# A fused Mamba, attention and feed-forward block: attention stage and its last tile rebuilt

**Trace summary.** How to read it: one execution, slowest core, us unless ns; L and a number is a source line. 1 busy time by engine, 2 the same in 40 slices (tenths; PEclk the granted TensorE clock), 3 DMA queues, 4 the chain that set the end, 5 groups by cost and what they waited for, 6 DMA issues and landing times. The chain is left out here.

```text
span 676.4 us, 10725 instructions
## 1 busy us (share of the span) xinstructions
PE 543.6 (80%) x3436; PEld 424.7 (63%) x3436; DVE 563.3 (83%) x830; ACT 482.1 (71%) x926; POOL 496.3 (73%) x478
## 2 busy tenths in 40 slices
PE   5856987887898898879979886688987779988853
PEld 3324755576765667767756775567866468777741
DVE  3065999998999999889989979999884888998950
ACT  1346968999987999898899989799934344544222
POOL 2011899889989988999977999999892857777212
PEclk9987899999899999999999989898897898989775
DMA  5150533221353322243413143433111010100000
GB/s 146 39 148 1 156 99 105 95 83 50 125 157 94 94 95 71 63 151 119 137 47 102 64 119 110 130 110 100 58 48 31 1 47 2 32 17 19 29 16 31
DMA packets 43867, 53.11 MB, mean 79 GB/s; under 512 B 5346, under 2 KB 22948, under 8 KB 43812
## 3 DMA queue, kind: packets, MB, share of 16 engines
q1 hardware_dynamic: 42676, 52.41, 25.5%
q10 hardware_dynamic: 1136, 0.02, 0.1%
HBM read 47.70 MB, written 2.62 MB: 74 GB/s over the span
## 5 line engine op out<-in xcount | busy, mean ns | idle before, releaser
L446 POOL TENSOR_TENSOR hC<-h,c_all 128x512 f32<-128x512 f32 x255 | 341.1, 1360 | 55.2 <-issue 31.6
L1285 PE MATMUL p_y<-ident,hC 128*128 128x128 f32 x1024 | 161.0, 284 | 22.0 <-POOL hC L446 17.1
L622 ACT ACTIVATE dA<-delta,a_neg 128x512 f32<-128x512 f32 x256 | 168.3, 712 | 13.7 <-DVE h L914 13.4
L613 ACT ACTIVATE duB<-duT,b_tok 128x256 f32<-128x256 f32 x384 | 162.8, 498 | 2.5 <-PE p_tr L1271 2.4
L914 DVE TENSOR_TENSOR_SCAN h<-dA,p_tr 128x512 f32<-128x512 f32 x128 | 149.9, 1201 | 16.3 <-ACT dA L622 12.3
L914 DVE TENSOR_TENSOR_SCAN h<-dA,h_last,p_tr 128x512 f32<-128x512 f32 x128 | 155.9, 1260 | 4.9 <-POOL hC L446 3.9
L1285 PEld LDWEIGHTS p_y<-ident,hC 128*128 128x128 f32 x1024 | 123.6, 146 | 51.7 <-POOL hC L446 35.0
L1271 PE MATMUL p_tr<-ident,duB 128*128 128x128 f32 x768 | 121.6, 285 | 32.4 <-ACT duB L613 17.8
L1271 PEld LDWEIGHTS p_tr<-ident,duB 128*128 128x128 f32 x768 | 92.1, 146 | 70.6 <-issue 39.4
L1188 PE MATMUL p_a<-xnT,w_conv 128*128 128x512 f32 x128 | 64.0, 601 | 0.0
L857 DVE TENSOR_TENSOR p_tr<-z_exp,b_all 128x512 f32<-128x512 f32 x64 | 57.9, 905 | 0.0
(11 more groups left out here) (156 smaller groups left out, 868.3 us busy)
## 6 DMA issues: line engine op xcount, KB each, us to landing
c_all<-bc_scratch SPq DMA_DIRECT2D x128, 256.0 KB, 3.2
b_all<-bc_scratch SPq DMA_DIRECT2D x32, 256.0 KB, 3.6
x_in<-in_L_attn_a_x_dram SPq DMA_DIRECT2D x4, 512.0 KB, 4.8
x_res<-in_L_attn_a_x_dram SPq DMA_DIRECT2D x8, 256.0 KB, 4.3
xa<-xs SPq DMA_DIRECT2D x8, 256.0 KB, 2.7
out_dram<-ob SPq DMA_DIRECT2D x8, 256.0 KB, 2.3
h<-in_L_attn_a_conv_w_dram SPq DMA_DIRECT2D x1, 512.0 KB, 6.0
bc_scratch<-xdbl SPq DMA_DIRECT2D x4, 128.0 KB, 3.0
```

The source lines that it names most:

```text
L446: pool.tensor_tensor(hC[:, k, :], h[:, k, :], c_all[:, q % NC, :], ALU.mult).then_inc(s_hC, 1)
L613: last = nc.scalar.activation(duB[:, q % NQ, t, :], duT[:, first:first + DI], ACT.Copy, scale=b_tok[:, col:col + 1])
L622: nc.scalar.activation(dA[:, q % NQ, dt, :], delta[:, first:first + HALF], ACT.Exp, scale=a_neg[:, dt * NS + i:dt * NS + i + 1]).then_inc( ...
L1285: last = nc.tensor.matmul(p_yT[:, at:at + P], hC[:, k, t * P:(t + 1) * P], ident[:, :], is_transpose=True, start=(v % HU == 0 and t % 2 == ...
```

**Old kernel.**

| what | value |
|---|---|
| device time, median of 3 runs (range) | 677.3 us (673.77 to 677.31) |
| the profiled execution: its own time / its span | 678.12 us / 676.4 us |
| busy share: VectorE, TensorE, GpSimd, ScalarE | 83%, 80%, 73%, 71% |
| VectorE's first operation of tile 0's logits (L1068) starts | 523.92 us |
| the same operation of tile 7 | 635.87 us |
| 560 to 580 us, busy of 20 us: TensorE, VectorE, ScalarE, GpSimd; granted clock | 19.28, 17.94, 10.74, 14.35; 0.95 |
| 600 to 620 us, the same | 16.98, 17.36, 8.02, 16.04; 0.83 |
| 620 to 640 us, the same | 15.02, 18.80, 4.91, 8.99; 0.84 |
| 660 to 677 us, busy of 17 us, the same order | 5.19, 0.00, 3.43, 4.23; 0.53 |

**Reference program.**

```python
x = x + mamba(layernorm(x))
x = x + ffn(layernorm(x))          # tanh(((h @ weight) @ aux_weight1) @ aux_weight2 + bias)
x = x + attn_b(layernorm(x))
x = x + ffn(layernorm(x))
...
def attn_b(x, Wq, bq, Wk, bk, Wv, bv, Wo, bo, pos_emb):
    S, B, _ = x.shape                         # S = 4, B = 1024: attention runs over the 4 samples
    q, k, v = split_heads(x @ Wq + bq), split_heads(x @ Wk + bk), split_heads(x @ Wv + bv)   # 16 heads of 8
    attn_logits = jnp.einsum('hbsd,hbtd->hbst', q, k) * scale
    gates = jax.nn.sigmoid(attn_logits)
    pos = jnp.cumsum(gates[..., ::-1], axis=-1)[..., ::-1]      # at most 4
    logits_int = jnp.einsum('hbsd,dn->hbsn', q, pos_emb[0])
    # linear interpolation of logits_int between floor(pos) and ceil(pos)
    attn_logits = attn_logits + logits_ceil * w + logits_floor * (1.0 - w)
    attn = jax.nn.softmax(attn_logits, axis=-1)
    out = jnp.einsum('hbst,hbtd->hbsd', attn, v)
    return out @ Wo + bo
```

**Patch.** Attention reads x in place in `xs`; the copies to `xa` are gone. Tile 0's statistics are taken inside the last Mamba turn (after state unit 59), its rstd is computed there on GpSimd, and its transposition and its q and k projections go ahead of the rest of the last Mamba turn, through the banks of `p_a`. In that turn VectorE multiplies state units 61 and 63 by C (unit 63 alone before).

In the logits the "+1" of the gates moves from VectorE to ScalarE. The clamped pieces become `max(pos, 2m)` with second differences of the position embedding as factors, `pos` itself being the first piece; the four pieces and the score term lie side by side in `cl` and one `tensor_reduce` adds them, in place of three additions. The value products of a tile now stand ahead of the residual of the tile before. The feed-forward's bias is written to PSUM by ScalarE instead of by a TensorE product with a row of ones. The last tile's products, transpositions, output projection, residual, statistics, normalisation (on VectorE), feed-forward, tanh, sum (on VectorE) and store are in two halves of two samples each, through buffers and banks of their own.

```diff
+        ob_end = sb("ob_end", [P, NB, P])
+        x3_end = sb("x3_end", [P, NB, P])
+        xn_end = sb("xn_end", [P, NB, P])
+        xT_end = sb("xT_end", [P, NB * P])
+        ft_end = sb("ft_end", [P, NB * P])
...
+        o_end = (p_a[:, 0, :], p_y[:, 1, :])
...
+        HC_DVE = (61, 63)
...
-            for j in range(2, TT):
-                sp.wait_ge(c_xn[0], j - 1)
-                if j == TPH:
-                    sp.wait_ge(s_x2, 2 * NB)
-                load_x(j)
-                if j >= 6:
-                    store(j - 6)
-            for j in range(TT - 6, TT):
+            for j in range(TT - 1):
                 store(j)
-            sp.wait_ge(s_out, 16 * TT)
+            for part in range(2):
+                sp.wait_ge(c_out, TT + part)
+                sp.dma_start(of[:, 2 * part:2 * part + 2, TT - 1, :], ob_end[:, 2 * part:2 * part + 2, :]).then_inc(s_out, 16)
+            sp.wait_ge(s_out, 16 * (TT + 1))
...
-                    if prep or v < NU - 1:
+                    if prep or v not in HC_DVE:
                         pool.tensor_tensor(hC[:, k, :], h[:, k, :], c_all[:, q % NC, :], ALU.mult).then_inc(s_hC, 1)
...
+                    if not prep and v == AT["rstd3"]:
+                        attn_rstd(0, 0, first=True)
...
-                if begun(j, 1):
+                if j == 0:
+                    add_ffn(NB - 1, 1)
+                elif j < TT - 1:
                     attn_rstd(1, j - 1, first=(j == 1))
-                else:
...
-            attn_rstd(0, 0, first=True)
...
+            def power(a, tiles, count):
+                pool.wait_ge(c_vep[a], count)
+                pool.nop(nofuse=True)
+                pool.tensor_tensor(c_rstd[:, a, tiles], c_ve[:, a, tiles], neg_half[:, tiles], ALU.pow).then_inc(c_rs[a], 1)
+
             finish(TT - 3)
+            pool.wait_ge(c_xn[1], TT - 2)
+            power(1, slice(0, NB), TT - 1)
+            for part in range(2):
+                power(0, slice(2 * part, 2 * part + 2), TT + 1 + part)
             finish(TT - 2)
-            attn_rstd(1, TT - 1)
-            finish(TT - 1)
...
+                act.wait_ge(c_tn, j + 1)
+                nc.scalar.activation(g[:, :, :, :], g[:, :, :, :], ACT.Identity, bias=1.0).then_inc(c_th, 1)
+
+            def ffn_begin():
+                nc.scalar.activation(p_a[:, 1, :].rearrange("p (s c) -> p s c", c=DM), f_ball[:, :].unsqueeze(1).to_broadcast([P, NB, DM]),
+                                     ACT.Copy).then_inc(c_fb, 1)
...
                 nc.scalar.activation(ft[:, :], p_a[:, 1, :], ACT.Tanh).then_inc(c_tanh, 1)
+                if not ends(j, 2):
+                    act.wait_ge(c_tanh, j + 1)
+                    ffn_begin()
...
+            normalise3(0)
+            take_out(NB, "xT", xT3[:, 0, :], ACT.Copy)
+            take_out(NB, "q", qT[:, 0, :, :].rearrange("p s t -> p (s t)"), ACT.Identity, bias=bq_col[:, :])
+            take_out(NB, "k", kT[:, 0, :, :].rearrange("p s t -> p (s t)"), ACT.Identity, bias=bk_col[:, :])
             yt_out(NB, 2)
-            normalise3(0)
             yt_out(NB, 3)
-            turned(c_t1, xT3[:, 0, :], c_e1, 0)
-            qk_out(0)
             normalise3(1)
             base_out(0)
             gates(0)
-            turned(c_t1, xT3[:, 1, :], c_e1, 1)
+            turned(c_t1, xT3[:, 1, :], c_e1, 0)
             qk_out(1)
             normalise3(2)
             for j in range(TT):
                 act_step(j)
-            turned(c_t2, oT[:, :], c_e2, TT - 1)
-            normalise4(TT - 2)
-            turned(c_t3, xT4[:, :], c_e3, TT - 2)
...
+            def o_out(part):
+                act.wait_ge(c_t2, TT + part)
+                cols = slice(2 * part * P, (2 * part + 2) * P)
+                nc.scalar.activation(oT[:, cols], p_tr[:, 1 - part, cols], ACT.Copy).then_inc(c_e2, 1)
+
+            def xT_out(part):
+                act.wait_ge(c_t3, TT + part)
+                cols = slice(2 * part * P, (2 * part + 2) * P)
+                nc.scalar.activation(xT_end[:, cols], p_tr[:, 2 - part, cols], ACT.Copy).then_inc(c_e3, 1)
+
+            def ffn_end_out(part):
+                act.wait_ge(c_ffn, TT + part)
+                cols = slice(2 * part * P, (2 * part + 2) * P)
+                nc.scalar.activation(ft_end[:, cols], (p_y, p_a)[part][:, 0, cols], ACT.Tanh).then_inc(c_tanh, 1)
+
+            for part in range(2):
+                o_out(part)
+            act.wait_ge(c_t3, TT - 1)
+            nc.scalar.activation(xT4[:, :], p_tr[:, 3, :], ACT.Copy).then_inc(c_e3, 1)
+            xT_out(0)
             ffn_out(TT - 2)
-            normalise4(TT - 1)
-            turned(c_t3, xT4[:, :], c_e3, TT - 1)
-            ffn_out(TT - 1)
+            xT_out(1)
+            for part in range(2):
+                ffn_end_out(part)
...
+            def stats3(j, first=False):
+                dve.wait_ge(s_x2, 2 * NB - 1 + j // TPH)
+                dve.nop(nofuse=True)
+                attn_stats(0, x_at(j), j, first)
...
+            def times_c(v):
...
+                dve.wait_ge(s_cld[q % NC], 16 * ((NB - 1) * (NSH // NC) + q // NC) + 16)
+                nc.vector.tensor_tensor(hC[:, k, :], h[:, k, :], c_all[:, q % NC, :], ALU.mult).then_inc(s_hCend, 1)
...
+                    if not prep and v in HC_DVE:
+                        times_c(v)
+                    if not prep and v == AT["stats3"]:
+                        stats3(0, first=True)
...
-                link(nc.vector.tensor_scalar(gf, gf, 1.0, None, ALU.add))
-                link(nc.vector.tensor_tensor_scan(pos[:, :], restart[:, :, :].rearrange("p a r -> p (a r)"), gf, 0.0, ALU.mult, ALU.add))
-                for m in range(NB):
-                    last = nc.vector.tensor_scalar(cl[:, m, :], pos[:, :], float(2 * m), float(2 * m + 2), ALU.max, ALU.min)
+                link(nc.vector.tensor_tensor_scan(cl[:, 0, :], restart[:, :, :].rearrange("p a r -> p (a r)"), gf, 0.0, ALU.mult, ALU.add))
+                for m in range(1, NB):
+                    last = nc.vector.tensor_scalar(cl[:, m, :], cl[:, 0, :], float(2 * m), None, ALU.max)
                 link(last)
...
-                nc.vector.tensor_tensor(lg[:, :, :, :], p_tr[:, 0, 0:NB * NB * NH].rearrange("p (s r h) -> p s h r", r=NB, h=NH),
+                nc.vector.tensor_tensor(cl[:, NB, :].rearrange("p (s h r) -> p s h r", h=NH, r=NB),
+                                        p_tr[:, 0, 0:NB * NB * NH].rearrange("p (s r h) -> p s h r", r=NB, h=NH),
                                         base[:, :, :].unsqueeze(3).to_broadcast([P, NB, NH, NB]), ALU.add).then_inc(c_lgp, 1)
-                ca = cl[:, :, :].rearrange("p m (a r) -> p (m a) r", r=NB)
+                ca = cl[:, 0:NB, :].rearrange("p m (a r) -> p (m a) r", r=NB)
                 nc.vector.tensor_tensor(ca, ca, p_tr[:, 3, NB * NH:NB * PW].unsqueeze(2).to_broadcast([P, NB * NB * NH, NB]), ALU.mult).then_inc(c_pread, 1)
+                dve.wait_ge(c_lgp, j + 1)
                 dve.wait_ge(c_pread, j + 1)
-                link(nc.vector.tensor_tensor(cl[:, 0:2, :], cl[:, 0:2, :], cl[:, 2:4, :], ALU.add))
-                link(nc.vector.tensor_tensor(cl[:, 0, :], cl[:, 0, :], cl[:, 1, :], ALU.add))
-                link(nc.vector.tensor_tensor(lf, lf, cl[:, 0, :], ALU.add))
+                link(nc.vector.tensor_reduce(lf, cl[:, :, :].rearrange("p m x -> p x m"), AX.X, ALU.add))
                 link(nc.vector.tensor_reduce(mx[:, :, :], lg[:, :, :, :], AX.X, ALU.max))
                 nc.vector.tensor_tensor(lg[:, :, :, :], lg[:, :, :, :], mx[:, :, :].unsqueeze(3).to_broadcast([P, NB, NH, NB]),
                                         ALU.subtract).then_inc(c_sub, 1)
...
-            def values(j):
+            def values(j, part=None):
+                rows = slice(0, NB) if part is None else slice(2 * part, 2 * part + 2)
+                n = rows.stop - rows.start
...
                 weights(j, k)
+                if j == TT - 1:
+                    for part in range(2):
+                        values(j, part)
+                else:
+                    values(j)
                 if begun(j, 1):
                     residual(j - 1, first=(j == 1))
-                values(j)
...
-            stats3(0, first=True)
-            last_hC()
...
-            residual(TT - 1)
...
+            def normal(src, dst, a, t):
+                return nc.vector.tensor_scalar(dst[:, t, :], src[:, t, :], c_mv[:, a, t, 0:1], c_rstd[:, a, t:t + 1], ALU.subtract, ALU.mult)
+
+            def add_eps(a, tiles, count):
+                dve.wait_ge(c_var[a], count)
+                dve.nop(nofuse=True)
+                nc.vector.tensor_scalar(c_ve[:, a, tiles], c_mv[:, a, tiles, 1], EPS, None, ALU.add).then_inc(c_vep[a], 1)
+
+            def residual_end(part):
+                tiles = slice(2 * part, 2 * part + 2)
+                dve.wait_ge(c_wo, TT + part)
+                dve.wait_ge(c_xb, TT)
```

(146 more changed lines are left out.)

140 lines of the change are left out of this document (69 added, 71 removed).

**Outcome.** Change in run time: -2.7%.

The changed kernel takes 657.4 us (median of 4 runs, 656.55 to 657.84) against 675.94 us (673.77 to 677.31, 4 runs) for the kernel before on the same chip: ratio 0.9727, 95% interval 0.9693 to 0.9761, a gain of 18.5 us. The profiled executions differ by a little more, 676.4 to 655.6 us or 20.8 us of span, because the profiled run of before (678.12 us) lay above its median.

A forecast was written before the change was run, and what follows sets the result against it. It took the Mamba stage up to about 500 us as untouched and VectorE as setting attention's steps. Gains of 4 us (start), 12 us (eight steps) and 11 us (tail) sum to 27: 677.3 - 27 = 650 us, range 639 to 662.

The forecast's parts named there:

- The start: From the first statistics to tile 0's first logits operation, 21 us with VectorE mostly idle: 4 us gained.
- The steps: Attention's eight steps, 16.0 us apart: without "+1", one clamped piece and three additions, about 2 us less each; 12 us counted.
- the way to be wrong: Reduction reading addends 256 elements apart costs 4 us, not 1.4; with ScalarE delays, time near 682 us; slower given 0.03.
- the forecast's rule: In attention's eight steps: VectorE, busy about nine tenths, sets the steps, 16.0 us apart.
- TensorE as the next limit: In the steps: TensorE, up to 19.3 of 20 us busy, may hold steps back, though the 1.12 us bias product leaves.
- The order of products and residual: At the tail: value products ahead of the residual take 2.1 us of residual and statistics off the chain.
- The end: From the residual ahead of the last products to the last sum, 26.3 us: about 15 us added up, 11 counted.

**Why the prediction came out right, with the steps mis-sized.**

The forecast was 650 us, 27 us faster, with 639 to 662 as the range; 657.4 us was measured, 18.5 us faster. Direction and range held; the gain was put half as high again as it was. The forecast reckoned from 677.3 us; the kernel before took 675.94 us beside the changed one.

- **Main cause.** The gain has no single source. By place, in the two traces (20.8 us apart): 10.4 us behind tile 7's scan of the gates, where the last tile runs in halves and its value products no longer stand behind a residual; 7.0 us in the seven steps before it, all of it work that VectorE no longer does or is no longer held up in (busy 93.19 us against 100.25, idle 11.8 against 11.7); 3.4 us ahead of tile 0. By part, by what the time lost when it was undone alone: the value products ahead of the residual 9.9 us, the reduction in place of three additions 7.7 us, the last tile in halves on its own routes 5.5 us, the bias on ScalarE 1.0 us. The first two depend on each other: either one undone alone puts 5.5 us back into the steps, and three parts undone together (with the halves) put the steps back by 5.1 us and cost 12.1 us in all, not 23.1. The "+1" moved to ScalarE was put back in no run; by the traces it took 4.1 us of VectorE's time in the steps.
- **The start, 4 us forecast, 3.4 us in the trace.** The forecast called VectorE mostly idle there; it was busy 10.7 of 21.1 us. The first statistics came 6.5 us earlier, but the state products and the output projection of the last Mamba half still had to be done before the scores. Tile 0's scan moved from 524.25 to 520.82 us. Equal code ahead of this point put it anywhere from 520.25 to 522.61 us in the seven kernels that have the early tile 0, so this term is uncertain by 2 us.
- **The steps, 12 us forecast, 7.0 us in the trace: the term that failed.** It counted about 2 us a step, most of it from three additions of 3.2 us that one reduction of 1.4 us replaces. Both sizes were wrong. The 3.2 us were those of one step, with GpSimd's work beside the additions; over the seven steps the additions took 17.1 us, 2.4 us a step. And the reduction took 2.39 us. So this replacement took 0.4 us off VectorE in seven steps, where the forecast's sizes give 12.6 us. What came instead were 4.1 us from the "+1" and 2.3 us from scans that GpSimd held up less; the forecast hadn't counted the latter, which is luck. The clamped pieces gave nothing (7.5 us against 7.2), because GpSimd held them up in three steps, against one before.
- **Why the reduction took 2.39 us.** The 1.4 us were worked out from the 1.21 us of a product over 1,024 elements. With its addends side by side (a kernel that adds up the wrong elements) it took 1.49 us, so it was the distance of 256 elements between them, which the forecast had named as the way to be wrong, but priced at 4 us. That kernel took 654.4 us, only 3.0 us less, where eight times 0.9 us are 7.2. So the forecast's rule, that a microsecond off VectorE is a microsecond off the steps, held for the change as a whole but not for this one: the shorter reduction let the next operation run into GpSimd's sum (0.92 instead of 0.42 us), and the first step didn't shorten. In the change itself that step was 19.69 us before and 19.42 after, and VectorE stood 5.06 us in it for tile 1's gates, so the 2 us were not to be had there.
- **Why the reduction is worth having although it is dearer.** It took 2.39 us against 1.6 us for three additions undisturbed. But with the additions put back into the changed kernel, they took 3.2 to 4.3 us in five of eight tiles, beside GpSimd's sums, and the kernel took 665.07 us (7.7 us more, of which 1.8 us lay ahead of tile 0 in the trace, where nothing differed). The Trainium skill says so in "SBUF — State Buffer", section "Who interferes with whom": a VectorE instruction with two SBUF inputs contends with a GpSimd instruction that reads SBUF, and `tensor_reduce` never contends on trn2. The traces agree: 0.42 us alone and 1.38 us beside GpSimd for the same addition; 2.36 to 2.41 us for every reduction of the changed kernel. But this worth holds for the new order of products and residual, in which the sums fall on this place in the step. In the old order the additions are no dearer: 17.1 us over seven steps in the kernel before, 16.8 us with the additions, the old order and a whole last tile put back together, against 16.7 us for the reductions.
- **TensorE as the next limit.** The forecast feared that it might hold steps back. It didn't: with the bias product back on it (1.12 us a step) the middle steps stayed at 14.5 us and the kernel took 658.39 us, 1.0 us more; by the trace the end grew by 1.7 us.
- **The order of products and residual.** The forecast counted it once, 2.1 us at the last tile. Undone alone it cost 9.9 us: 4.4 us at the end and 5.5 us in the steps. At the end, 2.1 us are the residual and statistics on the chain, as forecast, and 2.1 us are clamps held up beside GpSimd's sums (2.81 us against 0.70), which the forecast hadn't seen. In the steps, 2.4 us net are likewise longer operations of VectorE (in the last step alone, at a granted clock of 1.00, the clamps took 2.0 us more), and 3.1 us are waits for exponentials. These waits came about so: TensorE stood 4.88 us for the value products against 2.58 for the same tile in the changed kernel, its 16 transpositions took 3.68 us against 3.18, the projections of q and k came 3.1 us later in the step (2.3 us by the start, 0.7 by the clock), and the exponentials stand behind the copies of q and k on ScalarE. The two steps with these waits took 16.84 and 16.39 us against 14.5, at granted clocks of 0.85 and 0.90. The kernel before had the same pattern: a 17.50 us step at a granted clock of 0.84. A kernel with the exponentials ahead of the copies was not tried.
- **The end, 11 us forecast, 10.4 us in the trace.** With the last tile whole again the end was 35.4 us against 29.8, so 5.6 us are the halves and routes. Of the rest, 2.1 us are the residual and statistics that no longer stand ahead of the products, and 1.3 us the shorter way from scan to weights (8.6 against 9.9 us), because GpSimd's sums no longer fall on the scan and the clamps, which gave more than the dearer reduction took; the last 1.4 us were not separated.

**What to carry to other kernels.**

An operation in a pipelined step is not judged by one of its durations. Its time has to be added up over all steps: the three additions took 3.2 us in the step that was looked at and 2.4 us on average, and so their replacement gained almost nothing over the kernel before. Where another engine's work falls in the step decides which operation is held up; one that isn't lengthened there (the reduction) can be worth 0.8 us more of its own time, and what is saved can be lost at once to the next operation that meets that engine. Within an engine's fixed order, try first the operation whose result starts another engine's long work, here the value products before the residual; undone alone, no other part cost more, though about half of it came from GpSimd's work no longer falling on VectorE's clamps and other operations, at which the swap wasn't aimed. Parts of a change that shift the same work don't add up, so their worth has to be measured both alone and together.

**What the runs showed of the hardware.**

- A `tensor_reduce` over 256 groups of five float32 took 2.39 us with the addends 256 elements (1,024 bytes) apart and 1.49 us with them side by side, 1.87 and 1.16 ns an element; a reduction of 64 groups of four adjacent elements took 0.42 us. The Trainium skill has a rule for it in "SBUF — State Buffer", section "Door 1: The DMA port swizzle": SBUF is read in lines of 16 bytes, and an access that crosses to a new line pays. The trace agrees in direction for VectorE; the page gives no factor, the runs give 1.6 for the whole instruction.
- An addition over 256 elements with both inputs in SBUF took 0.42 us or 1.38 us, and with the three additions put back a held one ended within 0.3 us of the end of the GpSimd operation beside it (592.54 against 592.26 us). Three `max` operations over 256 elements, with one tensor input each, took 0.70 us together, and 2.67 or 2.81 us beside two GpSimd sums of 512 elements.
- The same 16 transpositions of 128x128 took 1.97 us in most steps, those with a granted clock of 1.00 among them. They took 3.18 us after TensorE had stood 2.58 us, and 3.68 us after it had stood 4.88 us: the granted clock of that last step was 0.85 on average, between the levels of 1.2 and 2.4 GHz, and 1.00 in the next. In the same run, with the residual ahead of the products, they took 1.97 us once after a stand of 2.98 us, so the length of the stand alone doesn't say what they will take.
